# Joint attention: a second pass of scores, keys by queries, in place of turned probabilities, and the joint part's order changed on all engines

## The chip, the core and the metric

One NeuronCore of a Trainium2 chip runs the whole program as one launch. The metric is device time in microseconds, the median of three runs. TensorE, VectorE (DVE), ScalarE (ACT) and GpSimd (POOL) each work through their own list of instructions in order and meet only at semaphores; SyncE (SP) issues the transfers. All data are fp32.

## The reference

Eight examples, each of 36 image patches and 128 words. A patch embedding, a four-layer text encoder with banded attention, and then one joint block over all 164 tokens of an example, 192 wide, 12 heads of 16. The change touches the joint block alone:

```python
h = jnp.concatenate([patches, words], axis=1)        # (8, 164, 192)
q, k, v = (jnp.einsum('bne,fe->bnf', layernorm(h), w).reshape(8, 12, 164, 16) for w in (w_q, w_k, w_v))
dots = jnp.einsum('bhnd,bhmd->bhnm', q, k) / jnp.sqrt(16)
attn = jax.nn.softmax(dots, axis=-1)
out = jnp.einsum('bhnm,bhmd->bhnd', attn, v)         # then heads side by side, w_o, b_o
h = h + out
h = h + ffn(layernorm(h))                            # 192 -> 768, gelu, -> 192
```

## The kernel before

The text encoder runs first, in 16 steps (four layers by four pairs of examples). The joint block follows in four pairs `p` of two examples `b`, its opening mixed with the end of the last text step. Every engine has an order written out by hand: an opening, then `j_even(p)` and `j_odd(p)` for pairs 1 to 3 (lines 745 and 761 on ScalarE, 1223 and 1245 on VectorE, 1771 and 1816 on TensorE), then a tail for the last pair. While example `b` is scored, the pair before (`q`) is turned back, projected and sent through its MLP, the pair before that (`z`) gets its second MLP matmul and is stored, and the pair after (`n`) gets queries, keys and values.

The 164 tokens of an example are cut into two halves of 82. Queries, values and keys lie with four strips of 32 partitions (`r`) by three groups (`l`), one head for each: in `jqv` a strip has 16 rows of queries and 16 rows of values, in `jk` 16 rows of keys already times -0.25. `j_project` (L1553) makes half of the heads of a pair in 48 matmuls.

One half of an example goes through these steps:

1. `j_scores(b, half)` (L1575), TensorE: 12 matmuls, 16 rows of queries by 16 rows of keys, out 82 queries by 164 keys for each head. Strip `r` writes PSUM bank `r`, so a half fills banks 0 to 3. A bank with its three heads is a tile `i`, eight tiles to an example.
2. `j_largest` (L1085), VectorE: the smallest of each row (the scores have their sign turned), 82 x 3 for a tile.
3. `j_prob` (L688), ScalarE: `exp(-score + smallest)`, three instructions for a tile, since the bias is another for each head; out to `jps`.
4. `j_transpose_probs` (L1593), TensorE: six turns of 82 x 82 a tile, back into the bank that the scores had.
5. `j_prob_T` (L698 on ScalarE, L1093 on VectorE): one copy a tile into `jpT`, keys by queries. From the third example on VectorE makes two of each four copies.

`j_weigh(b)` (L1602) then multiplies values by `jpT`. The scores of the second half wait until the four copies of the first have emptied the banks. The values carry a column of ones, so the sum of the probabilities comes out of the same matmul and `j_normalise` divides by it.

Other names that the change or the prediction use: `x_rstd`, `x_apply`, `j_inputs` make the normed input of a pair and turn it; `j_turn_values` turns the value rows; `j_turn_back`, `j_transpose_attention`, `j_project_words`, `j_project_image` take the weighed values to the output projection; `j_mlp_in`, `j_mlp_up`, `j_mlp_down` are the MLP; `j_gelu_of` needs another table on ScalarE, and a one-element Exp behind it loads the exponential's again. `h1T_copy`, `up_alone`, `mlp_down(STEPS - 1, ...)`, `gelu(STEPS - 1, ...)` are the last text step, interleaved with the opening.

## Time and profile before

| | |
|---|---|
| three runs, us | 594.8, 591.28, 594.4 (median 594.4) |
| profiled execution, us | 590.61 |
| its span, first to last instruction, us | 587.7 |
| TensorE matmuls busy | 556.7 us, 95% |
| TensorE weight loads busy | 479.5 us, 82% |
| VectorE, ScalarE, GpSimd busy | 364.7, 375.3, 176.4 us |
| transfers, mean | 27 GB/s |
| mean granted clock of TensorE | 0.991 of full |

The times of the steps come from the profiled execution alone. A busy TensorE is not one at its peak: its matmuls are pipelined and their ends are modelled, so in the lists in order of time the distance from a start to the next start tells what a group takes, and its length is a little more. An fp32 matmul has two records, a turn has one. `banks_s` are PSUM banks 0 to 3 and `banks_m` 4 to 7; `hid` stands for `jqv` and `jk`, which lie in its storage, `ps` for `jps`, and `mask` for `jpT`.

### The profile page before, as it was taken

What the parts mean: (1) busy time and instruction counts of PE and PEld (TensorE: products, weight loads), DVE (VectorE), ACT (ScalarE), POOL (GpSimd) and SP (SyncE); (2) the same over time, 40 slices, a digit from 0 to 9 for tenths busy, and PEclk for the clock granted to TensorE, in tenths of its full rate; (3) what the DMA queues carried; (4) which work ended last, traced back from release to release, by engine and by line L of the source; (5) the groups of instructions that cost most, each with busy time, mean ns of one, the idle gap of its engine ahead of it and who ended that gap; (6) DMA issues with size and microseconds to landing.
All of it is one profiled execution on the core that took longest, in us unless ns stands there. A gap on an engine that the chain in (4) does not pass through costs nothing. (4 is left out here: it accounts for less than half of the span.)

```text
span 587.7 us, 16846 instructions
## 1 busy us (share of the span) xinstructions
PE 556.7 (95%) x6399; PEld 479.5 (82%) x6399; DVE 364.7 (62%) x926; ACT 375.3 (64%) x825; POOL 176.4 (30%) x237
## 2 busy tenths in 40 slices
PE   6889999999999999999999999889989999998997
PEld 6778889889879888888888888676868888887886
DVE  6748678668668667677686686744346546446431
ACT  1357775775875876776866866634776675764841
POOL 5724335334444443453443443311000000000000
PEclk9999999999999999999999999999988999998999
DMA  6960020011120011111001100000000000000000
GB/s 113 261 143 2 2 21 10 0 34 36 54 20 10 0 30 40 54 11 19 0 29 41 54 0 2 1 4 2 4 1 3 2 3 19 3 3 18 2 15 21
DMA packets 41038, 15.99 MB, mean 27 GB/s; under 512 B 28299, under 2 KB 40033, under 8 KB 40994
## 3 DMA queue, kind: packets, MB, share of 16 engines
q1 hardware_dynamic: 40610, 14.58, 11.0%
q0 software_dynamic: 384, 0.79, 0.7%
q8 instruction: 32, 0.52, 0.4%
q14 instruction: 12, 0.10, 0.1%
HBM read 14.35 MB, written 1.01 MB: 26 GB/s over the span
## 5 line engine op out<-in xcount | busy, mean ns | idle before, releaser
L443 POOL TENSOR_TENSOR ps<-ps,mx 128x512 f32<-128x512 f32 x96 | 100.2, 1044 | 145.6 <-DVE mx L906 145.4
L903 DVE TENSOR_TENSOR ps<-banks_s,mask 128x512 f32<-128x512 f32 x96 | 65.5, 682 | 39.2 <-PE banks_s L1359 39.2
L695 ACT ACTIVATE ps<-banks_s,jmx 82x164 f32<-82x164 f32 x192 | 58.2, 397 | 35.3 <-DVE jmx L1091 35.3
L595 ACT ACTIVATE pT<-banks_s 128x512 f32<-128x512 f32 x96 | 51.4, 585 | 39.7 <-PE banks_s L1368 39.6
L589 ACT ACTIVATE ps<-ps 128x512 f32<-128x512 f32 x96 | 59.4, 630 | 23.7 <-POOL ps L443 23.7
L1470 PE MATMUL banks_m<-w,f 128*128 128x192 f32 x384 | 68.9, 330 | 0.1
L906 DVE TENSOR_REDUCE mx<-ps 128x4 f32<-128x512 f32 x96 | 65.9, 686 | 3.3
L1470 PEld LDWEIGHTS banks_m<-w,f 128*128 128x128 f32 x384 | 61.6, 190 | 5.0 <-issue 5.0
L1091 DVE TENSOR_REDUCE jmx<-banks_s 82x3 f32<-82x492 f32 x64 | 38.4, 659 | 34.3 <-PE banks_s L1589 34.3
L1368 PE MATMUL banks_s<-ident,ps 128*128 128x128 f32 x384 | 50.2, 273 | 1.5 <-ACT ps L589 1.5
L1368 PEld LDWEIGHTS banks_s<-ident,ps 128*128 128x128 f32 x384 | 44.1, 140 | 4.7 <-ACT ps L589 2.3
L1437 PE MATMUL banks_m<-h1T,w 128*128 128x256 f32 x180 | 45.3, 387 | 0.7 <-ACT h1T L540 0.7
L1437 PEld LDWEIGHTS banks_m<-h1T,w 128*128 128x128 f32 x180 | 32.8, 189 | 9.6 <-issue 4.6
L584 ACT ACTIVATE f<-banks_m,b 128x256 f32<-128x256 f32 x96 | 38.3, 473 | 1.9 <-PE banks_m L1461 0.2
L507 POOL TENSOR_TENSOR jve<-jmv,eps 128x3 f32<-128x3 f32 (+2 forms) x5 | 1.0, 193 | 123.2 <-DVE jmv L1121 123.2
L1359 PE MATMUL banks_s<-k,q 32*128 32x256 f32 x384 | 36.4, 400 | 0.8 <-ACT pT L595 0.8
L1599 PE MATMUL banks_s<-ident,ps 82*82 82x82 f32 x384 | 33.7, 238 | 0.0
L1599 PEld LDWEIGHTS banks_s<-ident,ps 82*82 82x82 f32 x384 | 30.3, 122 | 1.8 <-issue 0.5
L1359 PEld LDWEIGHTS banks_s<-k,q 32*128 32x128 f32 x384 | 22.5, 184 | 10.0 <-issue 8.9
L1324 PE MATMUL banks_m<-hT,wqk 97*128 97x256 f32 (+1 forms) x128 | 30.5, 380 | 0.1
L1099 DVE COPY mask<-banks_s 82x492 f32<-82x492 f32 x22 | 13.7, 661 | 27.3 <-PE banks_s L1599 27.3
L705 ACT ACTIVATE mask<-banks_s 82x492 f32<-82x492 f32 x42 | 22.4, 586 | 11.6 <-PE banks_s L1599 11.4
(225 smaller groups left out, 1078.8 us busy)
## 6 DMA issues: line engine op xcount, KB each, us to landing
w<-in_w SPq DMA_DIRECT2D x4, 576.0 KB, 4.2
ln<-in_ln SPq DMA_DIRECT2D x8, 192.0 KB, 3.0
w<-in_w SPq DMA_DIRECT2D x4, 288.0 KB, 3.0
w<-in_w SPq DMA_DIRECT2D x12, 96.0 KB, 2.8
jw<-in_jw SPq DMA_DIRECT2D x2, 576.0 KB
hid<-in_patches SPq DMA_DIRECT2D x1, 864.0 KB
out<-jout SPq DMA_DIRECT2D x8, 96.0 KB
wqk<-in_wqkv SPq DMA_DIRECT2D x8, 72.0 KB
```

Source lines behind the costliest of these rows:

```text
L443: g.tensor_tensor(ps[i][:], ps[i][:], m, ALU.subtract).then_inc(s_centred, 1)
L589: a.activation(ps[i][:], ps[i][:], ACT.Exp, scale=SCALE).then_inc(s_prob, 1)
L595: a.activation(pT[i][:].rearrange("p r t -> p (r t)"), turned_bank(i), ACT.Copy).then_inc(s_pT, 1)
L695: m = a.activation(jps[r][:, l, :], bank[r][0:NH, l * N:(l + 1) * N], ACT.Exp, bias=jmx[:, i, l:l + 1], scale=-1.0)
L903: v.tensor_tensor(ps[i][:].rearrange("p (u j) t -> p u j t", u=2), score_bank(i).rearrange("p (u j t) -> p u j t", u=2, j=2), m, ALU.add). ...
L906: v.tensor_reduce(mx[:, i, :], ps[i][:], AX_X, ALU.max).then_inc(s_max, 1)
L1091: v.tensor_reduce(jmx[:, i, :], s_, AX_X, ALU.min).then_inc(j_max, 1)
L1359: m = t.matmul(score_bank(4 * g + r)[:, u * 2 * T:(u + 1) * 2 * T], q[rows_, u, :], k[rows_, u].rearrange("p j t -> p (j t)"), start=True, ...
L1368: m = t.transpose(turned_bank(i)[:, r * T:(r + 1) * T], ps[i][:, r, :], ident[:])
L1437: t.matmul(up_at(y, m), w1[:, m * 128:(m + 1) * 128], h1T[:, 0, :], start=(m not in (2, 3)), stop=False)
L1470: i = t.matmul(down_at(y)[:, u * D:(u + 1) * D], f[:, c, u * T:(u + 1) * T], w2[:, c, :], start=(c == 0), stop=(c == FC - 1))
L1599: m = t.transpose(bank[r][0:NH, (2 * l + k) * NH:(2 * l + k + 1) * NH], jps[r][:, l, k * NH:(k + 1) * NH], ident[0:NH, 0:NH])
```

## The change

The scores are still computed queries by keys and their row minima taken, but only for the minima. A minimum is written into column `32 r + 16` of `jlow`, a zeroed 82 x 128 tile for each half and group, so that one turn brings the minima of a strip into its seventeenth row. `j_turn_lowest` makes six such turns into bank 0. VectorE's `j_queries_with_lowest` multiplies `jqv` by a selector (one on query rows, zero on value rows) and adds bank 0: `jqa` has queries in rows 0 to 15 of a strip and the minimum in row 16. The key projection now has a stationary tile of 32 columns with zeros in the second 16 (`jwk`), and the copy of the keys adds `low_rows`, 0 or -1, as a bias, so row 16 of the keys is -1. `j_turned_scores` multiplies 17 rows of keys by 17 rows of `jqa`: out come scores minus minimum, keys by queries, and one exponential a tile writes them to `jpT`. Turns of probabilities, their copies and `j_prob_T` are gone. In the text's last MLP `up_at` uses another bank for its third part and `j_transpose_attention`, `UP_IN` and `image_in` use others. The orders of all engines in the opening, `j_even` and `j_odd` are written anew. `h1T_copy` of the last text step moves from VectorE to ScalarE.

The diff, cut: of the rewritten orders only the new lines stand here.

```diff
-        jwqkv = sb("jwqkv", [KD, KT, 3 * D])
+        jwk = sb("jwk", [KD, KT, H, 2, HD])
...
-        jps = [p_[:].rearrange("p r t -> p (r t)")[0:NH, 0:JR * N].rearrange("p (l t) -> p l t", l=JR) for p_ in ps[0:4]]
+        jqa = [p_[:].rearrange("p r t -> p (r t)")[:, 0:JR * N] for p_ in pT[0:2]]
+        jlow = [p_[:].rearrange("p r t -> p (r t)")[0:NH, 0:JR * 128].rearrange("p (l c) -> p l c", l=JR) for p_ in ps[0:2]]
...
-            sp.dma_start(jwqkv[:], a_["jwqkv"]).then_inc(s_jw, 16)
+            for k in range(KT):
+                sp.dma_start(jwk[:, k, :, 0, :], a_["jwqkv"][:, k, D:2 * D].rearrange("p (h d) -> p h d", h=H)).then_inc(s_jw, 16)
...
+            pool.wait_ge(s_pT_ps, group(STEPS - 1, 1))
+            for t_ in jlow:
+                i = g.memset(t_, 0.0)
+            i.then_inc(j_zero, 1)
...
                 a.activation(jk[n % 2].rearrange("p u (t c) -> p u t c", c=H)[:, :, :, JC * half:JC * half + JC],
-                             bank[at][:, 0:JR * N].rearrange("p (u t c) -> p u t c", u=2, c=JC), ACT.Copy, scale=-SCALE).then_inc(j_k, 1)
+                             bank[at][:, 0:JR * N].rearrange("p (u t c) -> p u t c", u=2, c=JC), ACT.Identity,
+                             bias=low_rows[:, 0:1], scale=-SCALE).then_inc(j_k, 1)
...
             def j_prob(b, *tiles):
                 for i in tiles:
-                    r = i % 4
-                    act.wait_ge(j_max, nth(b, i))
-                    if b or i >= 4:
-                        act.wait_ge(j_pT_ps, nth(b, i) - 4)
-                    for l in range(JR):
-                        m = a.activation(jps[r][:, l, :], bank[r][0:NH, l * N:(l + 1) * N], ACT.Exp, bias=jmx[:, i, l:l + 1], scale=-1.0)
-                    m.then_inc(j_prob_s, 1)
-            def j_prob_T(b, *tiles):
-                if b:
-                    act.wait_ge(j_pv, b)
-                for i in tiles:
-                    act.wait_ge(j_pT_ps, nth(b, i))
                     r, half = i % 4, i // 4
-                    to = jpT[:, :, JR * r:JR * r + JR, half * NH:(half + 1) * NH].rearrange("p k l t -> p l k t")
-                    a.activation(to, bank[r][0:NH, 0:JR * N].rearrange("p (l k t) -> p l k t", l=JR, k=2), ACT.Copy).then_inc(j_pT, 1)
+                    act.wait_ge(j_turned, half_of(b, half))
+                    if b:
+                        act.wait_ge(j_pv, b)
+                    a.activation(jpT[:, half, JR * r:JR * r + JR, :], bank[r][0:NH, 0:JR * N].rearrange("p (l t) -> p l t", l=JR),
+                                 ACT.Exp, scale=-1.0).then_inc(j_prob_s, 1)
...
             def j_even(p):
                 b = 2 * p
                 n = p + 1 if p < LAST else None
                 j_weighed(b - 1)
+                if n:
+                    j_queries_and_values(n, 0, 7)
+                j_prob(b, 0, 1)
                 j_transposed_attention(p - 1)
+                j_prob(b, 2, 3)
                 if n:
+                    j_queries_and_values(n, 1, 4)
+                j_prob(b, 4, 5, 6, 7)
                 if n:
+                    j_values(n, 0, 5)
+                    j_values(n, 1, 4)
             def j_odd(p):
                 b = 2 * p + 1
                 n = p + 1 if p < LAST else None
                 j_weighed(b - 1)
+                if n:
+                    j_keys(n, 0, 5)
                 for i in range(4):
                     j_gelu_of(p - 1, i)
                 a.activation(table[:, 0:1], ones_row[0:1, 0:1], ACT.Exp)
                 if n:
                     j_values(n, 2, 6)
+                j_prob(b, 0, 1, 2, 3)
+                if n:
+                    j_keys(n, 1, 5)
+                    j_prob(b, 4, 5, 6, 7)
+                else:
+                    j_prob(b, 4, 5)
                     j_last_transposed_attention(0)
+                    j_prob(b, 6, 7)
...
+            h1T_copy(STEPS - 1, False)
             for c in range(3):
                 gelu(STEPS - 1, c)
             a.activation(table[:, 0:1], ones_row[0:1, 0:1], ACT.Exp)
+            j_prob(0, 0, 1, 2, 3)
+            j_queries_and_values(1, 0, 7)
...
+            v.memset(jwk[:, :, :, 1, :], 0.0)
...
+            def j_lowest(b, *tiles):
+                if b == 0:
+                    dve.wait_ge(j_zero, 1)
+                else:
+                    dve.wait_ge(j_low_ps, b)
                 for i in tiles:
                     r, half = i % 4, i // 4
+                    dve.wait_ge(j_score, half_of(b, half))
+                    s_ = bank[r][0:NH, 0:JR * N].rearrange("p (l t) -> p l t", l=JR)
+                    v.tensor_reduce(jlow[half][:, :, STRIP * r + HD], s_, AX_X, ALU.min).then_inc(j_max, 1)
+            def j_queries_with_lowest(b):
+                dve.wait_ge(j_low_ps, b + 1)
+                if b < 2:
+                    dve.wait_ge(s_pv, both(STEPS - 1, 1))
+                else:
+                    dve.wait_ge(j_turned, half_of(b - 2, 1))
+                v.scalar_tensor_tensor(jqa[b % 2], jqv[b // 2 % 2][:, b % 2, :], sel[:, 0:1], bank[0][:, 0:JR * N], ALU.mult, ALU.add).then_inc(j_qa, 1)
...
             def j_even(p):
                 b, q, z = 2 * p, p - 1, p - 2
+                j_lowest(b, 0, 1, 2, 3)
+                if p == 1:
+                    stats(1, STEPS - 1)
                 if p == 2:
                     xT_copy(3, 5)
+                if z >= 0 and p < LAST:
+                    j_sum_words(z)
+                j_lowest(b, 4, 5, 6, 7)
+                j_normalise(q, 0)
+                j_queries_with_lowest(b)
+                j_normalise(q, 1)
+                j_normalise(q, 2)
+                if p == LAST:
+                    j_sum_words(z)
                 if p == 1:
                     second_norm(STEPS - 1)
                 if z >= 0:
                     j_sum_image(z)
                 j_first_sum(q)
             def j_odd(p):
+                b, q = 2 * p + 1, p - 1
+                if p < LAST:
+                    j_lowest(b, 0, 1, 2, 3)
+                    j_norm(q)
+                else:
+                    j_lowest(b, 0, 1)
+                    j_norm(q)
+                    j_lowest(b, 2, 3)
+                j_x1T_copy(q)
                 if p + 2 < PAIRS:
                     x_stats(p + 2)
+                j_lowest(b, 4, 5, 6, 7)
+                j_queries_with_lowest(b)
+                if p + 2 < PAIRS:
                     x_apply(p + 2)
+                if p == LAST:
...
-                        w = jwqkv[:, k, D + e * HD:D + (e + 1) * HD] if keys else jwqv[:, k, e].rearrange("p c d -> p (c d)")
+                        w = (jwk if keys else jwqv)[:, k, e].rearrange("p c d -> p (c d)")
                         for r in range(R):
-                            i = t.matmul(o[STRIP * r:STRIP * r + (HD if keys else STRIP)], w, xT[:, k, :, RUN * r:RUN * r + RUN],
+                            i = t.matmul(o[STRIP * r:STRIP * r + STRIP], w, xT[:, k, :, RUN * r:RUN * r + RUN],
                                          start=(k == 0), stop=(k == 1))
...
-                if b == 0 and half == 0:
+                if half:
+                    pe.wait_ge(j_max, nth(b, 3))
+                elif b:
+                    pe.wait_ge(j_prob_s, nth(b - 1, JT - 1))
+                else:
                     pe.wait_ge(j_va, 2)
-                if b or half:
-                    prev = (b, 3) if half else (b - 1, JT - 1)
-                    pe.wait_ge(j_pT, copied_by(False, *prev))
-                    if copied_by(True, *prev):
-                        pe.wait_ge(j_pT_dve, copied_by(True, *prev))
...
+            def j_turn_lowest(b):
+                pe.wait_ge(j_max, nth(b, JT - 1))
+                for l in range(JR):
+                    for half in range(2):
+                        lo = l * N + half * NH
+                        m = t.transpose(bank[0][:, lo:lo + NH], jlow[half][:, l, :], ident[0:NH, 0:NH])
+                m.then_inc(j_low_ps, 1)
+            def j_turned_scores(b, half):
+                p, u = b // 2, b % 2
+                if half:
+                    pe.wait_ge(j_prob_s, nth(b, 3))
+                else:
+                    pe.wait_ge(j_qa, b + 1)
+                for l in range(JR):
+                    for r in range(R):
+                        rows_ = slice(STRIP * r, STRIP * r + HD + 1)
+                        i = t.matmul(bank[r][0:NH, l * N:(l + 1) * N], jk[p % 2][rows_, u, l * N + half * NH:l * N + (half + 1) * NH],
+                                     jqa[b % 2][rows_, l * N:(l + 1) * N], start=True, stop=True)
+                i.then_inc(j_turned, 1)
...
+            mlp_in(STEPS - 1)
+            mlp_down(STEPS - 2, 0)
             pe.wait_ge(j_va, third(0, 2))
+            pe.wait_ge(s_h1T, STEPS)
             j_inputs(1, 4)
+            mlp_down(STEPS - 2, 1)
+            j_scores(0, 1)
+            up_alone(STEPS - 1, 0)
             pe.wait_ge(x_T, 2)
             up_alone(STEPS - 1, 1)
+            j_turn_lowest(0)
+            up_alone(STEPS - 1, 2)
+            j_turned_scores(0, 0)
+            pe.wait_ge(s_gelu[0], STEPS)
+            j_project(1, 0, 7, False)
+            j_turned_scores(0, 1)
+            pe.wait_ge(s_gelu[1], STEPS)
+            j_project(1, 1, 5, False)
+            j_scores(1, 0)
+            pe.wait_ge(s_gelu[2], STEPS)
+            j_weigh(0)
             pe.wait_ge(j_qv, 3)
+            j_project(1, 0, 7, True)
+            j_scores(1, 1)
             pe.wait_ge(j_qv, 4)
+            j_project(1, 1, 5, True)
+            pe.wait_ge(s_z[1], STEPS)
+            j_turn_values(1, 0, 6)
+            j_turn_lowest(1)
             pe.wait_ge(j_k, 3)
+            j_turn_values(1, 1, 7)
+            pe.wait_ge(j_va, third(1, 0))
+            j_turn_values(1, 2, 6)
+            j_turned_scores(1, 0)
+            pe.wait_ge(j_va, third(1, 2))
+            mlp_down(STEPS - 1, 0)
+            j_turned_scores(1, 1)
             pe.wait_ge(j_ot, 1)
             pe.wait_ge(j_k, 4)
             j_inputs(2, 4)
+            mlp_down(STEPS - 1, 1)
...
             def j_even(p):
                 b, q, z = 2 * p, p - 1, p - 2
...
                 j_scores(b, 0)
                 if p == 1:
                     pe.wait_ge(x_T, 3)
                 else:
+                    pe.wait_ge(j_gelu, 4 * z + 4)
                 j_weigh(b - 1)
+                if z >= 0:
+                    j_mlp_down(z, 1, (0, FC) if n else (0, 3))
+                j_scores(b, 1)
+                pe.wait_ge(j_ot, b)
                 j_turn_back(q, 0, 4)
+                if p == 1:
+                    pe.wait_ge(s_z[1], STEPS + 1)
+                elif p == 2:
                     pe.wait_ge(x_T, 4)
                 j_turn_back(q, 1, 5)
                 j_turn_back(q, 2, 6)
+                if n:
+                    if z >= 0:
+                        pe.wait_ge(j_out, third(z, 1))
+                    j_project(n, 0, 7, False)
+                else:
+                    j_mlp_down(z, 1, (3, FC))
+                j_turn_lowest(b)
                 if z >= 0:
+                    pe.wait_ge(j_att, third(q, 0))
+                    j_mlp_down(z, 2)
+                j_turned_scores(b, 0)
                 j_transpose_attention(q)
+                if n:
+                    if z >= 0:
+                        pe.wait_ge(j_out, third(z, 2))
+                    j_project(n, 1, 4, False)
+                    pe.wait_ge(j_qv, 2 * n + 1)
+                else:
                     pe.wait_ge(j_out, third(z, 1))
                 j_project_words(q)
+                j_turned_scores(b, 1)
                 j_project_image(q)
                 if n:
+                    j_turn_values(n, 0, 5)
+                    j_turn_values(n, 1, 4)
             def j_odd(p):
                 b, q = 2 * p + 1, p - 1
                 n = p + 1 if p < LAST else None
                 j_scores(b, 0)
                 if n:
+                    pe.wait_ge(j_va, third(n, 1))
                 else:
                     pe.wait_ge(j_out, third(p - 2, 2))
                 j_weigh(b - 1)
                 if n:
+                    j_project(n, 0, 5, True)
+                j_mlp_in(q)
+                j_scores(b, 1)
                 j_mlp_up(q, 0)
                 j_mlp_up(q, 1)
+                j_turn_lowest(b)
+                if n:
+                    pe.wait_ge(j_k, 2 * n + 1)
                 j_mlp_up(q, 2)
                 pe.wait_ge(j_ot, b)
                 j_mlp_up(q, 3)
                 if n:
                     pe.wait_ge(j_gelu, 4 * q + 1)
                     j_turn_values(n, 2, 6)
+                j_turned_scores(b, 0)
+                pe.wait_ge(j_gelu, 4 * q + 3)
+                if n:
+                    j_project(n, 1, 5, True)
+                else:
                     j_turn_back(LAST, 0, 5)
                     j_mlp_down(q, 0)
+                j_turned_scores(b, 1)
+                if n:
+                    j_mlp_down(q, 0)
+                    if p + 2 < PAIRS:
+                        pe.wait_ge(j_k, 2 * n + 2)
+                        pe.wait_ge(j_va, third(n, 2))
+                        j_inputs(p + 2, 5)
+                else:
                     j_last_transpose_attention(0)
                     j_mlp_down(q, 1)
                     j_last_project(0)
```

## Rows read from the trace of the kernel before

**Rows 1.** Stretches: length, busy PE, PEld, DVE, ACT, POOL (xcount), clock, DMA share, GB/s
```profile
392.70:436.14 43.44, 40.20 (x728) 33.18 (x729) 18.76 (x52) 31.02 (x83) 3.80 (x7) 1.00 0.01 2
436.14:478.50 42.36, 40.05 (x777) 36.00 (x777) 23.38 (x57) 28.02 (x75) 2.09 (x4) 0.92 0.01 3
478.50:521.44 42.94, 41.93 (x808) 37.75 (x807) 21.54 (x48) 27.92 (x75) 1.04 (x2) 1.00 0.03 9
521.44:562.96 41.52, 37.43 (x428) 33.83 (x427) 21.30 (x50) 26.09 (x71) 1.44 (x4) 0.96 0.04 11
```

**Rows 2.** Groups by line from 360 us on: count | busy us, mean ns | idle before
```profile
L695 ACT ACTIVATE ps<-banks_s,jmx 82x164 f32<-82x164 f32 x192 | 58.2, 397 | 35.3 <-DVE jmx L1091 35.3
...
L1599 PE MATMUL banks_s<-ident,ps 82*82 82x82 f32 x384 | 33.7, 238 | 0.0
...
L705 ACT ACTIVATE mask<-banks_s 82x492 f32<-82x492 f32 x42 | 22.4, 586 | 11.6 <-PE banks_s L1599 11.4
...
L903 DVE TENSOR_TENSOR ps<-banks_s,mask 128x512 f32<-128x512 f32 x4 | 2.7, 682 | 0.0
```

**Rows 3.** Order of time, TensorE, an even half: start us, length us, what, count
```profile
485.82 1.02 PE L1599 MATMUL banks_s<-ident,ps 82*82 82x82 f32 x12
486.67 0.74 PE L1544 MATMUL banks_m<-ident,jatt 128*96 128x128 f32 x6
487.24 1.01 PE L1599 MATMUL banks_s<-ident,ps 82*82 82x82 f32 x12
...
490.14 1.08 PE L1589 MATMUL banks_s<-hid 16*82 16x164 f32 x24
491.15 1.57 PE L1630 MATMUL banks_m<-jwo,jaT 96*128 96x192 f32 x8
...
493.31 1.91 PE L1562 MATMUL banks_m<-xT,jwqv 96*32 96x82 f32 x96
495.15 1.05 PE L1599 MATMUL banks_s<-ident,ps 82*82 82x82 f32 x12
496.13 1.91 PE L1562 MATMUL banks_m<-xT,jwqv 96*32 96x82 f32 x96
```

**Rows 4.** Order of time, TensorE, the odd half behind it
```profile
501.10 1.88 PE L1612 MATMUL banks_m<-mask,jva 82*32 82x164 f32 x48
502.91 3.63 PE L1648 MATMUL banks_m<-jx1T,jw 96*128 96x164 f32 x24
...
516.15 1.07 PE L1572 MATMUL banks_m<-ident,hid 128*82 128x128 f32 x8
```

**Rows 5.** Stretch of two microseconds at the lower clock
```profile
438.00:440.00 2.00, 2.00 (x35) 1.31 (x25) 1.67 (x3) 0.94 (x3) 0.00 (x0) 0.50 0.00 0
```

**Rows 6.** Order of time, TensorE, around the two falls of the clock
```profile
436.14 1.08 PE L1589 MATMUL banks_s<-hid 16*82 16x164 f32 x24 [0.95 <-ACT mask L705]
437.15 3.08 PE L1612 MATMUL banks_m<-mask,jva 82*32 82x164 f32 x48
...
532.66 2.41 PE L1630 MATMUL banks_m<-jwo,jaT 96*128 96x192 f32 x8
```

**Rows 7.** Order of time, ScalarE: four copies, a table load
```profile
434.01 1.98 ACT L705 ACTIVATE mask<-banks_s 82x492 f32<-82x492 f32 x4
...
469.37 1.28 ACT L770 ACT_TABLE_LOAD   x1
```

**Rows 8.** Order of time, VectorE: four minima
```profile
491.29 2.40 DVE L1091 TENSOR_REDUCE jmx<-banks_s 82x3 f32<-82x492 f32 x4 [0.69 <-PE banks_s L1589]
```

**Rows 9.** Order of time, GpSimd: a memset, a copy of 384 columns
```profile
5.75 0.13 POOL L471 MEMSET eps<- 128x3 f32 x1
...
20.96 0.50 POOL L431 COPY pair_in<-hid 128x384 f32<-128x384 f32 x1
```

**Rows 10.** Order of time, SP's queue
```profile
32.57 7.62 SPq L391 DMA_DIRECT2D jwqv<-in_jwqkv  x4
81.37 6.61 SPq L352 DMA_DIRECT2D wqk<-in_wqkv  x9
```

More of the change, by code:

```diff
@@ L232, in image_in @@
         def image_in(q):
-            return bank[(6, 4, 3)[q]][0:IP, 0:D]
+            return bank[(4, 4, 3)[q]][0:IP, 0:D]
         LAST = PAIRS - 1
@@ L294, in program, with half_of @@
         j_qv_ps, j_qv, j_k_ps, j_k, j_v_ps, j_va = (sem(f"j_{n}") for n in ("qv_ps", "qv", "k_ps", "k", "v_ps", "values"))
-        j_score, j_max, j_prob_s, j_pT_ps, j_pT, j_pv = (sem(f"j_{n}") for n in ("score", "max", "prob", "pT_ps", "pT", "pv"))
-        j_pT_dve = sem("j_pT_by_vector")
+        j_score, j_max, j_low_ps, j_qa, j_turned, j_prob_s, j_pv = (sem(f"j_{n}") for n in (
+            "score", "lowest", "lowest_turned", "queries_with_lowest", "turned_score", "prob", "pv"))
+        j_zero = sem("j_lowest_zeroed")
         def nth(b, i):
             return JT * b + i + 1
-        def on_vector(b, i):
-            return b >= 2 and i % 4 >= 2 and not (b == B - 1 and i >= 4)
-        def copied_by(vector, b, i):
-            upto = [(c, j) for c in range(b + 1) for j in range(JT) if (c, j) <= (b, i)]
-            return sum(on_vector(c, j) == vector for c, j in upto)
+        def half_of(b, h):
+            return 2 * b + h + 1
         j_ot, j_ob, j_rden, j_att, j_aT_ps, j_aT, j_wo_ps = (sem(f"j_{n}") for n in ("ot", "ob", "rden", "att", "aT_ps", "aT", "wo_ps"))
@@ L1656, in j_mlp_down @@
                 to = words_in(q)[:, t * D:(t + 1) * D] if t < 2 else image_in(q)
-                for c in range(FC):
+                for c in range(*part):
                     i = t_.matmul(to, jf[:, c, lo:lo + rows_], jw2[:, c, :], start=(c == 0), stop=(c == FC - 1))
-                if t:
+                if t and part[1] == FC:
                     i.then_inc(j_down, 1)
@@ L1814, in j_even @@
-                j_mlp_in(q)
+                    j_turn_values(n, 0, 5)
+                    j_turn_values(n, 1, 4)
             def j_odd(p):
```

208 lines of the change are left out of this document (26 added, 182 removed).

## The prediction

> **What bounds the kernel now.** I read the busy times of the five engines stage by stage first [rows 1]. The change touches only the joint part, which begins with its first scores at 392.70 us. In the four stretches from there to the last weighing at 562.96, TensorE is busy for 40.20 of 43.44, 40.05 of 42.36, 41.93 of 42.94 and 37.43 of 41.52 us; ScalarE is busy for 31.02, 28.02, 27.92 and 26.09, VectorE for 18.76 to 23.38. The reader should see two things: the joint part is TensorE's own work end to end, and all its idle time there is 3.24 + 2.31 + 1.01 + 4.09 = 10.65 us. What ScalarE and VectorE save can therefore pay only through those 10.65 us. Next I read the groups by line [rows 2], to see what the removed work costs; then TensorE's instructions in order of time over one undisturbed pair [rows 3, 4], where the distance from one start to the next is what a step really takes. Last the granted clock: it is below 1.00 in the second and the fourth stretch [rows 1] and falls to 0.50, the lower of its two levels [rows 5]. There the first group, a weighing, takes 3.08 us instead of 1.88, and the same word projection 2.41 instead of 1.57 [rows 3, 4, 6]. There are six such groups, three in each stretch, and together they cost about 4.7 us. Ahead of both falls the engine did turns and then waited about 1 us, 0.95 in the first [rows 6].
>
> **What goes and what comes on TensorE.** Below, a batch's steps are S (scores of one half, 12 matmuls), TL (`j_turn_lowest`, six transposes) and TS (`j_turned_scores`, 12 matmuls).
> Gone are 384 transposes of 82 x 82 [rows 2]. Twelve of them take 0.85 us from start to start in one place and 0.98 in another [rows 3], so all take 27.2 to 31.4 us; I take 29.3.
> New are 16 TS. A TS has the tile, the moving length and the four row strips of an S, with 17 rows in a strip for 16; an S takes 1.01 us [rows 3]. So 16.2 us. The other end of this price is that 17 rows don't run four side by side. Matmuls of the same moving length with 96 rows in use, 24 records as in an S, take 3.63 us from first start to last end [rows 4], where an S takes 1.08 [rows 3], so a TS would cost 2.55 us more.
> New are 8 TL of six transposes. The nearest row is the six of the attention output, 0.57 us [rows 3]; by the small turns it would be half of 0.85. I take the first: 4.6 us.
> TensorE's work so falls by 29.3 - 16.2 - 4.6 = 8.5 us.
> The Trainium skill, page "Perfetto Trace Analysis", section "Transposes", says that a logical transpose should be done as a transpose and not as an ordinary matmul, since a transpose skips the arithmetic; this speaks against the change. By it the second pass should cost at least its doubled columns, some 1.7 us per TS, and the 8.5 us gain would be a loss of about 2.5, the time about 597. The S row disagrees for this shape: 12 matmuls of twice the columns in 1.01 us.
>
> Key projections get stationary tiles of 32 columns instead of 16. The value and query projections already have 32 and take 1.84 us [rows 3]; I cost nothing, and the bound is nothing either way.
>
> **ScalarE and VectorE.** ScalarE loses 192 exponentials of 82 x 164 and 42 copies of 82 x 492, 58.2 and 22.4 us [rows 2], and gets 64 exponentials of 82 x 492. The copy of that tile is the nearest row: 586 ns, four back to back 1.98 us [rows 7]. I take 0.52 each, 2.1 per half. VectorE loses 22 copies of such tiles and gets eight `j_queries_with_lowest` of 128 x 492 from PSUM; an addition of 128 x 512 from PSUM takes 682 ns [rows 2], and I take 0.67. The 64 minima stay. None of this is TensorE time. It counts only in the waits.
>
> **The waits.** In the old order a tile's exponentials, turns and copies followed each other bank by bank. In the new one a half is complete before the next may start: TS of the second half waits for the fourth exponential of the first (same banks), the next batch's S for the eighth, TL for the eighth minimum. I walked the new order with the durations above, 0.15 us from VectorE or ScalarE to TensorE (copies end at 435.99, S begins at 436.14 [rows 6, 7]) and 0.05 back. TensorE then waits:
> First, TS(b,1) behind the exponentials of half 0, 6.4 us in five places. Worked for batch 5: after the last `j_mlp_up` ScalarE still has a GELU of the same tile as the copies (0.58), a table load (1.28) [rows 7], a one-element exponential and a values copy (together some 0.5, less than one exponential and a half of the old size [rows 2]) and four exponentials (2.1): 4.5 us and three handovers of 0.35 together. TensorE fills that with one group of turned values (half of 1.07, less the overlap) [rows 4], TS 1.01 and a projection, 1.84 [rows 3], 3.3 us, and stands for 1.55. Batch 3 has the same, batch 7 has 1.1, batch 0 has 1.8 (behind the text layer's GELU) and batch 1 has 0.4.
> Second, S(b+1,0) behind the eighth exponential, 3.95 us in five places: 0.55, 0.7, 0.75, 0.4, and 1.55 for batch 7, where only the image projection stands between.
> Third, the chain minima, TL, `j_queries_with_lowest`, TS: four minima take 2.40 us [rows 8], so S(2,1), TS(2,0), TL(6), S(7,1) and three small ones wait 3.85 together.
> Fourth, 2.65 us: the word projection of the last even half waits 1.45 for the copied attention, which stands behind two exponentials on ScalarE with no projection left to fill; `j_mlp_in` of the last pair waits 0.65, and the rest is `j_mlp_up` behind its copy.
> New waits are 16.85 us, old ones 10.65: 6.2 us are given back.
>
> **Outside the steps.** Two `memset` on GpSimd stand ahead of `x_rstd(0)`, which feeds the first transposes of the joint part. Their bounds are a tiny memset, 0.13 us, and a copy of the same 384 columns, 0.50 [rows 9]; twice that is 0.26 to 1.0. What they delay is at the front of TensorE's order with no cover, and only some 0.2 us of it is free, so the price is 0.1 to 0.8; I take 0.6. Behind those memsets wait `x_rstd`, `x_apply(0)`, `j_inputs(0)` and all of TensorE. The key copy gets a bias operand, 0.1 us ahead of the first scores. At the end the last attention projection has no turns behind it any more, so the first last-layer transposes wait for the norm: 0.3 us. Together 1.0. The key weights come in two transfers of short rows instead of one long. Four of the same kind hold SP's queue for 7.62 us, so these cost some 3.5 us more; SP is then free until 81.37 [rows 10], and the data is wanted 290 us later. Without that cover the next layer's weights would come 3.5 us later. The memset of the padding runs before the embedding sums, which wait for gathered words anyway.
>
> **The sum.** -8.5 (work) + 6.2 (waits) + 1.0 (edges) - 4.7, since the two stretches at the low clock came after turns and waits that are gone or lie elsewhere: -6.0 us. The profiled execution took 590.6 us (span 587.7), which gives 584.6. The median of the runs shown is 594.4, 3.8 us above the profiled one, and part of that I hold for such stretches too; I add about half. Prediction 586.
>
> **The rivals.** *Waits half hidden.* My walk lets each step start at its worst; if half of the 16.85 us is filled, because LDWEIGHTS run ahead and the exponentials start on the first bank, the time is 577.6. For it: the old middle pair with the same density waits only 1.01 us [rows 1]. Against it: the table load in the chain of the odd batches cannot move.
> *The low clock comes back as often as before.* Two stretches, 4.7 us: 590.7. For it: seven of the new waits are 1 us or longer, as were those ahead of the old falls. Against it: 42 fewer turns stand in each batch.
> *Nothing gained.* Every one of some 20 waits is 0.4 us longer than walked: 594.
> *A table load for the new key copy.* `j_keys` now uses Identity with a bias, a function that no row of before shows. If it evicted the exponential's table there would be two loads of 1.28 us in each of three pairs, in the chain of the odd batches: +7.7, 593.7. The Trainium skill, page "ScalarE: Activation LUTs", section "Table sets: the hidden batching unit", says that identity is in every table set; by that rule there is no load, and the chance is small.
> *Slower, by the strips.* If the 16 TS cost 2.55 us more each, it is 41 us: 627. It decides from 0.9 us more per TS, which makes 600.3. Against it stands that an S of the same banks takes 1.01.
> *Slower, by the clock.* If each of the seven waits of 1 us or more is followed by a stretch at 0.50 of 2.35 us' price: 602.5. Six are needed to be slower by 1%.
>
> **How the numbers follow.** Forecast 0.45 (its own range 582.5 to 589.5, from the bounds of the removed turns, +-2.1, of TL, -1.2, and of the waits); waits half hidden 0.22; clock as before 0.16; nothing gained 0.05; table loads 0.03; slower 0.09, of which the clock has 0.06. About 1% is what a measurement of this kernel can tell from no change, which is 588.5 and 600.3. Two thirds of the forecast's range lie below 588.5: 0.30 + 0.22 = 0.52 faster. The rest of it and the three cases near 590 to 594 give 0.39. The range 577 to 594 leaves out the slower cases and the lower part of the half-hidden one.
>
> **What would show it.** Right: TensorE busy about 38 of 41.7 us in the middle pair, its waits at TS(3,1) and TS(5,1) near 1.5 us with ScalarE's exponentials named; TS at 1.01 us; ScalarE's exponentials at some 0.55 us; the first transposes of the joint part 0.6 us later; clock at 1.00 throughout. Wrong: a TS well over 1.01 us, clock stretches at 0.50 behind the new waits, a table load at `j_keys`, or waits well off 16.85 us.

## The result, and the profile after

The median of 15 runs is 584.97 us (582.79 to 595.16), against 594.7 us for 15 runs of the kernel before (591.28 to 605.11). The two medians stand as 0.984 to 1; the ratio worked out without the longest runs of either kernel is 0.9867, with a 95% interval of 0.9836 to 0.9899: faster by 1.3%. The forecast was 586. The number came out; two of the terms that it was summed from did not, and their errors cancel for the most part.

The profiled execution of the changed kernel took 591.59 us (span 589.8, mean granted clock .974) and is one of the longer ones; runs near the median have a clock of .985 to .988. So it is read by steps that lie outside the stretches at the low clock. First busy times stage by stage, as in [rows 1]: from S(0,0) to S(2,0), from there to S(4,0), to S(6,0), and to the last weighing. (In S(b,h), b is the batch and h its half; TS and TL likewise.) Columns: length, busy PE, PEld, DVE, ACT, POOL, granted clock, share of the transfers, GB/s.

```profile
393.04:440.27 47.23, 45.62 (x740) 36.51 (x741) 18.09 (x47) 18.28 (x36) 2.90 (x5) 0.82 0.01 2
440.27:479.58 39.31, 36.10 (x797) 31.67 (x796) 20.89 (x57) 18.03 (x35) 2.98 (x6) 1.00 0.01 3
479.58:520.65 41.07, 39.51 (x815) 34.55 (x814) 18.12 (x42) 17.98 (x35) 1.04 (x2) 1.00 0.03 9
520.65:564.88 44.23, 40.60 (x438) 34.09 (x438) 18.13 (x42) 15.05 (x29) 1.04 (x2) 0.85 0.02 7
```

ScalarE fell from 26 to 31 us a stage to 15 to 18, far more than any stage was shortened. The third stage shows the change undisturbed, since both traces have it at 1.00: 41.07 for 42.94 us, with TensorE busy 39.51 for 41.93 us. The first and the last stage are longer than before because the clock is at .82 and .85 there.

Next the groups by line, from 360 us on, as in [rows 2] (count, busy us, mean ns, idle before):

```profile
L696 ACT ACTIVATE mask<-banks_s 82x492 f32<-82x492 f32 x64 | 32.0, 572 | 23.4 <-PE banks_s L1592 23.4
...
L1592 PE MATMUL banks_s<-pT,hid 17*82 17x164 f32 x384 | 17.3, 308 | 4.9 <-ACT mask L696 4.0 <-DVE pT L1079 0.8
...
L1079 DVE SCALAR_TENSOR_TENSOR pT<-hid,sel,banks_s 128x492 f32<-128x492 f32 x8 | 5.8, 726 | 13.2 <-PE banks_s L1580 13.2
L1580 PE MATMUL banks_s<-ident,ps 82*128 82x82 f32 x48 | 5.4, 252 | 0.5 <-DVE ps L1070 0.5
...
L679 ACT ACTIVATE hid<-banks_m,low_rows 128x492 f32<-128x492 f32 x6 | 4.1, 676 | 9.4 <-PE banks_m L1545 9.4
```

The new work is where it was put: 64 exponentials, 384 matmul records of the 17-row pass, eight subtractions of the lowest. Then TensorE in order of time over the middle pair, the same steps as in [rows 3, 4] (start, length, what, count, wait before it):

```profile
488.53 0.65 PE L1580 MATMUL banks_s<-ident,ps 82*128 82x82 f32 x6
489.01 2.12 PE L1650 MATMUL banks_m<-jw,jf 128*72 128x192 f32 x12
491.06 1.08 PE L1592 MATMUL banks_s<-pT,hid 17*82 17x164 f32 x24
492.07 0.77 PE L1527 MATMUL banks_m<-ident,jatt 128*96 128x128 f32 x6
...
499.39 1.08 PE L1571 MATMUL banks_s<-hid 16*82 16x164 f32 x24 [0.52 <-ACT mask L696]
...
514.47 1.91 PE L1545 MATMUL banks_m<-xT,jwk 96*32 96x82 f32 x96
517.38 1.08 PE L1592 MATMUL banks_s<-pT,hid 17*82 17x164 f32 x24 [1.00 <-ACT mask L696]
```

A TS (17 rows) takes 1.01 us from start to start, as an S does; a TL takes 0.48. The two waits of the pair are those foreseen, behind the eighth and the fourth exponential, and 0.52 and 1.00 us long.

Last TensorE around the two falls of the clock, as in [rows 5, 6], and two microseconds of the first:

```profile
413.27 1.08 PE L1592 MATMUL banks_s<-pT,hid 17*82 17x164 f32 x24 [1.44 <-ACT mask L696]
414.28 2.53 PE L1545 MATMUL banks_m<-xT,jwqv 96*32 96x82 f32 x96
416.75 1.95 PE L1571 MATMUL banks_s<-hid 16*82 16x164 f32 x24
418.62 3.51 PE L1604 MATMUL banks_m<-mask,jva 82*32 82x164 f32 x48
...
533.88 1.54 PE L1622 MATMUL banks_m<-jwo,jaT 96*128 96x192 f32 x8 [1.16 <-ACT jaT L712]
...
538.63 1.95 PE L1571 MATMUL banks_s<-hid 16*82 16x164 f32 x24 [1.39 <-ACT mask L696]
540.51 3.51 PE L1604 MATMUL banks_m<-mask,jva 82*32 82x164 f32 x48
```
```profile
417.00:419.00 2.00, 2.00 (x32) 1.50 (x32) 0.17 (x1) 0.45 (x1) 0.00 (x0) 0.50 0.04 8
```

Behind the wait ahead of TS(0,1), and again behind the two waits of the last pair, the same groups take nearly twice as long: a weighing 3.51 us instead of 1.88, an S 1.95 instead of 1.08. From about 415 to 432 and from 538 to 552 us TensorE runs at 0.50. The other two traces of the changed kernel (again, after_third) fall behind the same waits, from 413 and 540 us and from 414 and 534 us. The sum of the prediction had no such stretch; it stood there only as a rival.

### The profile page after: what moved, and what is told of

The parts are those of the page before. It is cut to its first block, busy times and chain, and to the rows that moved or that the text cites. A ratio compares the mean times of both kernels' runs of the same rounds, so it can differ in the third digit from the quotient of the medians.

```text
span 589.8 us, 16679 instructions
## 1 busy us (share of the span) xinstructions
PE 558.3 (95%) x6447; PEld 474.8 (81%) x6447; DVE 356.1 (60%) x912; ACT 331.8 (56%) x656; POOL 177.0 (30%) x239
## 3 DMA queue, kind: packets, MB, share of 16 engines
q1 hardware_dynamic: 42834, 14.29, 11.1%
HBM read 14.06 MB, written 1.01 MB: 26 GB/s over the span
## 4 chain that ended last, share of the span: by engine, by line
PE 86%; ACT 5%; DVE 3%; issue 2%; SPq 2%; POOL 1%; DMA 0%; ACTq 0%; DVEq 0%
PE banks_m L1453 11%; PE banks_s L1353 7%; PE banks_m L1422 7%; PE banks_s L1344 6%; PE banks_m L1309 5%; PE banks_m L1327 4%; PE banks_m L1444 4%; PE banks_m L1640 4%; PE banks_m L1371 4%; PE banks_m L1397 4%; PE banks_s L1571 3%; PE banks_m L1545 3%; PE banks_m L1318 2%; PE banks_m L1604 2%; PE banks_m L1288 2%
## 5 line engine op out<-in xcount | busy, mean ns | idle before, releaser
L1070 DVE TENSOR_REDUCE ps<-banks_s 82x3 f32<-82x492 f32 x64 | 38.4, 659 | 46.6 <-PE banks_s L1571 46.6
L696 ACT ACTIVATE mask<-banks_s 82x492 f32<-82x492 f32 x64 | 32.0, 572 | 23.4 <-PE banks_s L1592 23.4
L1444 PE MATMUL banks_m<-h1T,w 64*128 64x256 f32 x180 | 27.6, 411 | 0.0
L1371 PEld LDWEIGHTS banks_m<-pT,va 128*32 128x32 f32 x768 | 20.4, 109 | 8.1 <-issue 8.0
L1371 PE MATMUL banks_m<-pT,va 128*32 128x128 f32 x768 | 24.3, 274 | 2.4 <-issue 2.4
L1309 PEld LDWEIGHTS banks_m<-hT,wqk 97*128 97x128 f32 (+1 forms) x128 | 23.0, 190 | 4.3 <-issue 1.7
```

Source lines behind the costliest of these rows:

```text
L1309: i = t.matmul(TXT[2][:, j * 2 * T:(j + 1) * 2 * T], wqk[0:kdim(k), k, (0, 256)[j]:(0, 256)[j] + 128], hT[0:kdim(k), k, :], start=(k == 0) ...
L1371: m = t.matmul(weighed[STRIP * r:STRIP * r + STRIP, i * T:(i + 1) * T], va[:, u, h, :], pT[i][:, r, :], start=True, stop=True)
L1444: i = t.matmul(up_at(y, m), w1[rows_, lo:lo + 128], h1T[rows_, 1, :], start=False, stop=(m >= 2))
```

## The experiments

Two questions stood open. Are the falls of the clock set off by the new waits (theory A), or do they come anyhow (theory B; each expectation says what A and B mean there)? And what is the change worth with the clock out of the way? Only the lines that matter of each edit are shown. The first four kernels ran on one chip, the other eight on a second one; where two chips are compared, it is by the length of the joint part in the traces.

**The changed kernel again, and fills in its long waits.** A fill is a matmul whose result nobody reads, into a free bank.

```
+def j_fill(n, at):
+    for i in range(n):
+        t.matmul(bank[at][:, 0:N], jw1[0:KD, i % 2, 0:128],
+                 xT[:, i % 2, 0, :], start=True, stop=True)
 # fill_open
 j_project(1, 0, 7, False)
+pe.wait_ge(s_z[1], STEPS)
+j_fill(9, 6)
 j_turned_scores(0, 1)
 # fill_last: last pair only
-j_mlp_down(z, 2)
+j_mlp_down(z, 2, (0, 3))
 j_turned_scores(b, 0)
 j_transpose_attention(q)
+j_mlp_down(z, 2, (3, FC))
...
 j_project_image(q)
+j_fill(9, 5)
 # fill_both: all of it
```

> The changed kernel as it stands, beside its variants. Both theories: 583 to 595 us as before, the runs near 583 with a mean granted clock of .99 and one stretch at 0.50, those above 590 with .974 or less and two stretches or more.

> Nine matmuls of 96 x 164 that nobody reads fill most of the 1.44 us that TensorE waits ahead of TS(0,1) (9 x 0.15 = 1.3 us by the 24 of one up group in 3.6 us). Theory A, that wait sets off the stretch at the low clock which follows it: no group between 410 and 435 us runs at 0.50, the wait ahead of TS(0,1) is about 0.1 us, and as that stretch cost 8.4 us in the trace of the changed kernel the median falls by 4 to 8.5 us, to 577 to 581. Theory B, the clock falls on account of the work ahead (short moving tiles, 17 rows to a strip) and not of the wait: the stretch stays, and the median is within 1.5 us of the changed kernel's.

> In the last pair half of the previous images' down projection moves behind the turned attention, so that it covers the 1.16 us wait ahead of the word projection, and nine matmuls that nobody reads cover the 1.39 us wait ahead of S(7,0). Theory A: no group of the last pair runs at 0.50 (that stretch cost 6.2 us in the trace of the changed kernel) and the wait of 1.16 is saved outright; runs with that stretch gain 7 us, runs without it 1 us, the median 1 to 7. Theory B: 1 us from the wait, the stretch as often as before.

> Both of the fills. Theory A: mean clock 0.995 or more, no stretch at 0.50 in the joint part, 576 to 579 us, and the runs within 1 us of each other. Theory B: about 584 us and the runs as far apart as before.

| | runs | median, us | clock of the runs |
|---|---|---|---|
| again | 5 | 587.37 | .971 to .988 |
| fill_open | 4 | 583.66 | .983 to .991 |
| fill_last | 4 | 584.08 | .983 to 1.00 (one) |
| fill_both | 4 | 580.00 | 1.00 in three, .997 |

Each fill takes away the stretch behind its own wait and leaves the other: in the trace of fill_open the opening stays at 1.00 and the last pair falls; in that of fill_last the opening falls and the last pair stays (and there is a short fall from about 378 us, behind the 1.67 us wait for the first turns). Two stretches of fill_open, then the same two of fill_last:

```profile
420.00:437.00 17.00, 16.23 (x375) 13.83 (x364) 8.84 (x23) 6.86 (x15) 1.05 (x2) 1.00 0.01 3
518.00:540.00 22.00, 18.97 (x230) 14.59 (x228) 11.68 (x31) 6.64 (x13) 1.04 (x2) 0.86 0.04 13
...
420.00:437.00 17.00, 16.82 (x362) 13.88 (x355) 7.53 (x20) 5.73 (x13) 1.05 (x2) 0.82 0.01 2
518.00:540.00 22.00, 21.29 (x299) 17.53 (x297) 11.46 (x30) 6.27 (x14) 1.04 (x2) 1.00 0.04 13
```

With both, three of four runs are at 1.00 throughout and the four lie within 2.2 us (579.36 to 581.58), where those of the kernel without fills span 9. Against the kernel before the ratio is 0.9744 (0.9677 to 0.9812). That goes with theory A, though fill_open alone gave 3.7 us and not the 4 to 8.5 expected, and fill_both is 1 us above its 576 to 579. The expectation had the price of a fill wrong by a factor of two, as TensorE in order of time shows in fill_both:

```profile
410.85 2.77 PE L1637 MATMUL banks_m<-xT,jw 96*128 96x164 f32 x18
```

Nine fills leave 18 records and take 2.77 us, 1.3 more than the wait; the 24 records of an up group are 12 matmuls. Thus fill_both carries some 2.6 us of surplus work, and it could be that surplus which keeps the clock up; fills of the right size follow below.

**Longer waits where they were harmless.** To the two fills, an exponential run twice in batches 3 and 5:

```
+a.activation(jpT[:, 1, 0:JR, :],
+             bank[0][0:NH, 0:JR * N].rearrange("p (l t) -> p l t", l=JR),
+             ACT.Exp, scale=-1.0)
 j_prob(b, 0, 1, 2, 3)
```

> The changed kernel with both fills, and in batches 3 and 5 one exponential of a tile is run twice ahead of the first half's exponentials, its second result thrown away, so that the waits ahead of TS(3,1) and TS(5,1) grow from 1.00 to some 1.5 us. Theory A, the length of the wait decides (1.0 us was harmless there in four traces, 1.44 us ahead of TS(0,1) was not): +1.0 us directly, and a stretch at 0.50 of 6 to 8 us' price behind one or both, 587 to 597 us in all. Theory B, the place decides (a pair in full flow keeps its clock): 581 us, clock 1.00.

Runs of 580.8, 582.52, 586.76 and 587.65 us, clocks of 1.00, .997, .988 and .988. The profiled one (clock .988) has short falls from about 378 and 446 us too, far from the lengthened waits, so the clocks of the runs don't tell where those fell; the reading rests on this one trace. In it, TensorE in order of time:

```profile
473.31 1.73 PE L1595 MATMUL banks_s<-pT,hid 17*82 17x164 f32 x24 [1.46 <-ACT mask L696]
474.98 4.21 PE L1657 MATMUL banks_m<-jw,jf 128*128 128x192 f32 x12
...
518.54 1.08 PE L1595 MATMUL banks_s<-pT,hid 17*82 17x164 f32 x24 [1.46 <-ACT mask L696]
```

The first wait of 1.46 us is followed by a stretch at 0.50 (the down projection 4.21 us instead of 2.22), the second, just as long, is not, and one run of four has no fall at all. None of the eight other traces with 1.00 us at these two places has a fall there. So the place does not protect, and theory B as stated falls; that it was the longer wait which brought the fall is likely, but one fall does not show it. Theory A holds at most as a chance, not as a rule.

**The table load in the chain of the odd batches.** The kernel leaves out the GELU of the first three pairs, and with it the table loads around it, so it is good for its times alone.

```
 # j_gelu_of, the end of its activation
-                             ACT.Gelu).then_inc(j_gelu, 1)
+                             ACT.Copy).then_inc(j_gelu, 1)
```

> The changed kernel with both fills, and the GELU of the first three pairs is replaced by a copy, so that the activation is left out there and no table load stands between it and the exponentials. Theory A, the chain GELU, table load, values copy, four exponentials sets the first waits: the 1.00 us ahead of TS(3,1) and TS(5,1) and the 0.58 ahead of TS(7,1) vanish, 2.6 us less, about 577.4. Theory B, they are set by something else (the banks, the minima): 580.0 as before.

Median 577.67 us, as theory A had it (577.4); from S(0,0) to the last weighing 158.72 us for 160.88 in fill_both, 2.2 less. TensorE in order of time, at TS(3,1):

```profile
468.15 1.08 PE L1592 MATMUL banks_s<-pT,hid 17*82 17x164 f32 x24 [0.26 <-ACT mask L696]
```

TS(3,1) and TS(5,1) wait 0.26 instead of 1.00, TS(7,1) not at all instead of 0.58: 2.06 us by rows, so the chain is the one that was walked. The waits ahead of TS(3,1) and TS(5,1) don't vanish, as had been expected: what is left waits for TS(b,0) and four exponentials.

**Every TS twice.**

```
-for l in range(JR):
+for l in range(2 * JR):
+    l = l % JR
```

> The changed kernel with both fills and every matmul of the second pass of scores issued twice. Theory A, a TS costs what it takes from start to start, 1.01 us, and TensorE is the bound nearly everywhere: +16.2 us less what falls on ScalarE's slack, 594 to 597. Theory B, the strips don't run side by side at 17 rows: +41 us more. Theory C, ScalarE's exponentials are the bound: under +8 us.

Median 591.26 us; from S(0,0) to the last weighing 171.95 us for 160.88 in fill_both, +11.1. It lies below the expected 594, because a second TS right behind the first is cheaper than the first, and because waits take some of it. TensorE in order of time, at TS(3,1):

```profile
474.02 1.91 PE L1593 MATMUL banks_s<-pT,hid 17*82 17x164 f32 x48 [0.26 <-ACT mask L696]
```

Two take 1.91 where one takes 1.08: 0.83 each, 13.3 for 16, less the same 2.06 us of waits (1.00 to 0.26 twice, 0.58 to nothing) is 11.2. So the strips run side by side at 17 rows (theory B would give 41 more), and TensorE is the bound, not ScalarE's exponentials (theory C: under 8 more).

**The kernel before with fills.** The fill reads `jw1` on both sides here.

```
+j_fill(6, 7)                       # ahead of the embedded text's turn and of S(2,0)
+j_fill(5, 7 if p == 1 else 6)      # ahead of the turns back, first and last pair
+j_fill(6, 6)                       # ahead of S(2,1) and S(6,1)
+j_fill(4, 5)                       # ahead of S(7,0)
```

> The kernel before, with matmuls of 96 x 164 that nobody reads in six of its waits of 0.73 to 1.07 us (ahead of the embedded text's turn at 400.7 us, S(2,0), the turns back of the first and the last pair, S(2,1) and S(6,1), S(7,0)). Theory A, also here the low clock follows such waits: clock .997 or more and a span near 583, that is 587.7 less the 4.7 us that its two stretches cost; the change would then be worth 583 less 578 = 5 us at the full clock, where the prediction had 1.3, and the rest of the 9.7 us between the medians is low clock. Theory B, the low clock of the kernel before has to do with its many small turns: clock about .986 as before, 594 us.

Median 590.44 us, clock 1.00 in nine of ten runs and .997 in the tenth, where 19 runs of the kernel before had .960 to .997 on the same chip. Its 38 fills are 11.5 us in waits of 6.4, for the same reason as above. The clock follows theory A. The span, expected near 583 us, is 588.4, and the time says nothing yet; before_exact has shorter fills.

**Fills of the right size.**

```
 # fill_exact: fill_both with, in place of nine each,
+j_fill(5, 6)      # ahead of TS(0,1)
+j_fill(4, 5)      # ahead of S(7,0)
 # fill_behind: fill_exact, but
 j_turned_scores(0, 1)
+j_fill(5, 6)      # behind it
 # before_exact: before_filled with 3, 3, 2, 3, 2
```

> Both fills at their right size. The earlier fills were twice as long as reckoned: one such matmul leaves two records, and nine took 2.77 us ahead of TS(0,1) and 2.67 ahead of S(7,0), 1.3 us more than either wait. Now five and four, 1.5 and 1.2 us. Theory A, the wait sets off the low clock and the fill only has to cover it: clock 1.00, the surplus of 1.3 + 1.3 us gone, 577.4. Theory B, it was the surplus of work that kept the clock up: falls come back in some runs, 577 to 590.

> The same kernel, but the five matmuls of the opening stand behind TS(0,1) instead of ahead of it, so that the work is the same and the wait of 1.44 us is back. Theory A, the wait: falls to 0.50 behind TS(0,1) in most runs (clock .988 to .991 there), directly +1.1 us (1.5 less the 0.35 us wait ahead of S(1,0)) and some 5 more where it falls, 579 to 586. Theory B, the added work is what keeps the clock up: clock 1.00, 578.5.

> The kernel before with its six fills halved to three or two matmuls each, 0.9 or 0.6 us, so that they fit into the waits (38 of 0.30 us were 11.5 us in waits of 6.4). Theory A: clock 1.00 nearly always and a span of 583, 585 us; less fill_exact plus the 1 us that its moved half of a down projection saves, the change is then worth about 7 us at the full clock, where the prediction's own sum had 1.3. Theory B: with the surplus gone the falls are back, 588 to 597.

> The changed kernel once more, on the chip of the three beside it: 583 to 593 us, clock .971 to .991.

| | runs | median, us | range, us | runs at clock 1.00 |
|---|---|---|---|---|
| fill_exact | 4 | 578.37 | 577.77 to 580.06 | 4 |
| fill_behind | 4 | 580.45 | 579.96 to 590.2 | 3, and one .980 |
| before_exact | 10 | 587.50 | 587.12 to 592.37 | 7, the others .991 to .997 |
| after_third | 11 | 585.95 | 583.87 to 593.83 | 0 (.971 to .988) |
| before | 19 | 595.21 | 590.3 to 607.46 | 0 (.961 to .991) |

fill_exact has next to no surplus and keeps 1.00 in all its runs, so its theory B falls. Its time missed the 577.4 by 1 us: from S(0,0) to the last weighing it takes 159.09 us, 1.8 less than fill_both, not 2.6. Of the kernels that compute the whole program it is the fastest: 0.9761 of the kernel before (0.9671 to 0.9851), and about 1.3% under the changed kernel.

fill_behind answers in between, and against theory A in its simple form. The wait is back, as TensorE in order of time shows, and the clock of the eight microseconds around it is 1.00:

```profile
413.30 1.08 PE L1592 MATMUL banks_s<-pT,hid 17*82 17x164 f32 x24 [1.44 <-ACT mask L696]
414.31 1.66 PE L1637 MATMUL banks_m<-xT,jw 96*128 96x164 f32 x10
```
```profile
412.00:420.00 8.00, 6.70 (x190) 5.89 (x194) 1.05 (x2) 4.30 (x9) 0.00 (x0) 1.00 0.02 4
```

Three of four runs stay at 1.00, with five full matmuls behind the wait. So the wait of 1.44 us need not be followed by a fall; the wait itself costs what was reckoned (1.1 us, 160.18 for 159.09 from S(0,0) to the last weighing). That the work behind the wait keeps the clock up is possible and not shown: here one run in four fell, and in fill_last, the same wait with nothing added behind it, three in four, which are too few to tell the two apart.

Now the worth of the change at the full clock. The busy times of the same four stages of fill_exact, and then of the second and fourth of before_exact:

```profile
392.63:433.11 40.48, 39.42 (x751) 31.55 (x751) 18.09 (x47) 18.05 (x36) 2.89 (x5) 1.00 0.01 3
433.11:472.57 39.46, 36.25 (x796) 31.71 (x795) 20.89 (x57) 18.03 (x35) 2.98 (x6) 1.00 0.01 3
472.57:513.64 41.07, 39.51 (x815) 34.56 (x814) 18.10 (x42) 17.98 (x35) 1.04 (x2) 1.00 0.03 9
513.64:551.72 38.08, 35.60 (x446) 30.41 (x447) 18.13 (x42) 15.05 (x29) 1.04 (x2) 1.00 0.03 8
```
```profile
438.44:478.61 40.17, 39.20 (x787) 35.30 (x787) 23.12 (x57) 27.64 (x75) 2.09 (x4) 1.00 0.01 3
...
523.34:563.95 40.61, 38.02 (x441) 34.47 (x441) 21.18 (x50) 26.04 (x71) 1.43 (x4) 1.00 0.04 11
```

For the kernel before, the first and third stage are taken from [rows 1] (43.44 and 42.94, at 1.00), the second and fourth from here (40.17 and 40.61): 167.2 us. fill_exact has 159.1, and 1.0 more without the moved half of the down projection, whose wait went from 1.16 to 0.18: 160.1. At the full clock the change is worth about 7.1 us in the joint part. This can be somewhat low: the third stage of the kernel before, which has no fill in it, took 43.47 us in the trace of before_filled and 44.73 in that of before_exact (1.03 of it in one stop for which the profile shows no cause), also at 1.00, against the 42.94 used here. The medians of the two filled kernels, 587.5 and 578.37, are 9.1 apart, 8.1 without that 1.0. So it is 7 to 8 us.

## Why the prediction was right, and where it was not

**The bound: right.** TensorE is busy 36 to 40 of 38 to 41 us in the stages at 1.00, and doubling its new work lengthens the kernel by what the rows give. Ten microseconds and more saved on ScalarE in each stage pay only where TensorE had waited for it.

**The work: right, 0.9 us too large.** The terms were 16.2 us for 16 TS, 4.6 for TL, 29.3 for the turns, together -8.5. TS came at 1.01 us, TL at 0.42 to 0.53 (once 0.65) instead of 0.57. The four stages at the full clock give TensorE's busy time: after, 150.78 less nine fills of 0.30 us, 148.1; before, 40.20 and 41.93 from [rows 1], and 39.20 and 38.02 of before_exact less five and seven fills, 155.7. So -7.6. The sign "busy about 38 of 41.7 us in the middle pair" did not follow from this: 41.93 less a quarter of 8.5 is 39.8, and 39.51 of 41.07 came.

The rule on turns that the prediction weighed, in the Trainium skill, page "Perfetto Trace Analysis", section "Transposes", speaks of the arithmetic that a turn skips and gives no price. The 1.7 us per TS was the prediction's own reading of it; the measured 1.01 us goes with the row of S.

**The waits: the right ones, nearly all too long.** They were walked at 16.85 us. At the full clock they are 11.1, from the traces of the changed kernel and of fill_exact:

| kind | walked | measured, us |
|---|---|---|
| TS(b,1), batches 0, 1, 3, 5, 7 | 1.8, .4, 1.55, 1.55, 1.1 | 1.44, 0, 1.00, 1.00, .59 |
| S(b+1,0), five places | .55, .7, .75, .4, 1.55 | 2.8 in all, the last 1.39 |
| minima, TL, subtraction, TS | 3.85 | .87, .82, .48, .47 |
| word projection, `j_mlp_in`, rest | 1.45, .65, .55 | 1.16, .48, 0 |

ScalarE's chain of batch 5, whose twin in [rows 7] was walked, shows why:

```profile
513.13 0.58 ACT L734 ACTIVATE jf<-banks_m 128x492 f32<-128x492 f32 x1 [1.10 <-PE banks_m L1640]
513.73 1.28 ACT L761 ACT_TABLE_LOAD   x1
515.02 0.20 ACT L761 ACTIVATE table<-ones_row 1x1 f32<-1x1 f32 x1
515.13 0.36 ACT L688 ACTIVATE jva<-banks_m 82x256 f32<-82x256 f32 x1
515.39 1.94 ACT L696 ACTIVATE mask<-banks_s 82x492 f32<-82x492 f32 x4
```

From the GELU to the end of the fourth exponential it is 4.20 us; 4.5 and 0.35 of handovers had been walked. The four exponentials take 1.94 (2.1 walked), the small one and the values copy 0.37 (0.5). TensorE fills 3.38 of it where 3.3 were counted. A few tenths in each link are a third of a wait, since a wait is the small difference of two long chains. The new waits equal the old 10.65 us to within a half (-7.6 and half a microsecond more of waits make the -7.1), so the 6.2 us that the sum gave back did not come: that term failed.

**The edges: 1.0 predicted.** The two `memset` take 0.77 us together, inside the bounds, but the first turns of the joint part wait 1.68 us where they had waited 1.54: 0.14, not 0.6; the two small operations behind them took 1.08 us where they had taken 1.46. The second norm of the tail waits 0.57 (0.3 predicted). The key copy takes 676 ns, and no table load stands at it: that rival is out.

**The clock: wrong.** The step that failed is "-4.7, since the two stretches at the low clock came after turns and waits that are gone or lie elsewhere". They came back behind the new waits. Of 31 runs of the changed kernel not one was at 1.00. At its full clock the kernel before would have a span of 587.7 less the 3.1 us by which its four stages exceed 167.2, or 584.6, which also shows that 4.7 was too much: at the slower clock some waits are hidden that show at the full one (0.93 ahead of `j_mlp_in` in the last pair of before_exact, none before). With some 2 us outside the span, its median then holds about 8 us of low clock, and that of the changed kernel about 6. So the change took some 2 us of low clock away, not 4.7. Both are taken from medians of runs that spread over 12 us and more, so this split is rough.

**The sum.** Predicted: -1.3 at the full clock and -4.7 by the clock, with 2.4 more taken off between the profiled run and the median, also as low clock: -8.4 from 594.4. Shown: 7 to 8 us at the full clock and some 2 by the clock, with -9.7 between the medians. Two of the rivals, "waits half hidden" and "the low clock comes back", both happened in good part (5.7 of 8.4 us of waits, and three quarters of the low clock), and as they pull in opposite directions the forecast between them held. That is luck in the number. "Slower by the clock" had the mechanism, but at its price it takes many falls, and the traces have two or three. Two figures behind the chances were off: six falls give 600.1, just short of the 600.3, so seven are needed; and six of the seven microseconds of the forecast's own range lie below 588.5, not two thirds.

## What to carry to other kernels

When TensorE is the bound, list its new waits of a microsecond and more and ask what the clock does behind each; a few matmuls nobody reads, cut to the length of the wait, or half a projection moved into it, gave back 1.3% here (585.95 to 578.37 us). Compare two orders with the low clock filled away in both, or the time measures the clock and not the order. A wait is a difference of chains: price its links from rows and give it a range downwards as wide as the sum of their roundings.

## What was not expected of the hardware

The clock does not follow a wait with certainty. Waits of 1.46 us in two like pairs of one execution were followed by 0.50 once and by 1.00 once. The wait ahead of the first turns, 1.54 to 1.68 us in all fourteen traces, was followed by a fall in two of them. The shorter waits are not safe either: in the trace of again some 3.4 us at the low clock began at 444 us, with no wait over 0.87 us near it, and in that of before_exact at 429 us, behind 0.41 us. A stretch, once begun, lasted up to 17 us though TensorE was busy all through it, as from 415 to 432 us in the changed kernel's first trace. What decides is open.

With two records to an fp32 matmul, a price per record is half the price per instruction: 0.15 and 0.30 us for 164 columns here. And TensorE loses time to nothing that the profile shows: in the key projections ahead of S(0,0) it stood 0.20 to 0.76 us for what the profile calls "issue", and in before_exact once 1.03 us in the middle of the joint part, at other places from run to run.
